# Later waits for TensorE's signals in both passes, the message kept in SBUF, and VectorE's two-SBUF reads in pieces, in a two-layer graph network

**Profile.** One profiled execution on the slowest core, in us unless ns is written; L12 is line 12 of the kernel. 1 busy time (PEld: TensorE's weight loads), 2 busy tenths in 40 slices (PEclk: granted clock), 3 DMA queues, 4 the chain that ended last, 5 costly groups with the idle time before them and its releaser, 6 DMA issues.

```text
span 2648.5 us, 37413 instructions
## 1 busy us (share of the span) xinstructions
PE 2036.3 (77%) x9234; PEld 1653.6 (62%) x9234; DVE 1456.0 (55%) x3208; ACT 1310.9 (49%) x2691; POOL 1626.2 (61%) x1689
## 2 busy tenths in 40 slices
PE   3787878787787887777547787787887778877878
PEld 2566666566665666656436666676666666666666
DVE  3355555455454554545435666666666566566666
ACT  4555555555454554545234454454454455445443
POOL 6666666666666666664466666566666666666650
PEclk9899989999899998998868999889899988889988
DMA  7788888888788887887456666666666666666662
GB/s 214 248 277 264 267 258 260 274 263 267 258 260 276 263 266 258 257 274 229 145 145 175 175 189 186 174 187 184 181 184 188 179 181 187 181 179 188 185 180 55
DMA packets 347352, 566.93 MB, mean 214 GB/s; under 512 B 48104, under 2 KB 213604, under 8 KB 347284
## 3 DMA queue, kind: packets, MB, share of 16 engines
q1 hardware_dynamic: 267098, 347.29, 43.1%
q0 software_dynamic: 79824, 218.08, 26.8%
q10 hardware_dynamic: 362, 0.85, 0.1%
HBM read 499.54 MB, written 66.49 MB: 214 GB/s over the span
## 4 chain that ended last, share of the span: by engine, by line
PE 37%; another core or an unknown queue 22%; DVE 16%; issue 14%; DVEq 5%; ACT 4%; DMA 0%; POOL 0%; ACTq 0%; POOLq 0%
PE bank L1055 10%; PE bank L999 10%; PE bank L1024 4%; PE bank L1072 4%; DVE m_lo L1325 4%; DVE sel L1250 2%; DVE m_all L1307 2%; DVEq L1269 2%; PE bank L981 2%; PE bank L896 2%; PE bank L969 2%; ACT m_all L739 1%; DVE st_n L1329 1%; PE bank L948 1%
## 5 line engine op out<-in xcount | busy, mean ns | idle before, releaser
L564 POOL DMA_INDIRECT m_all<-y_scratch,src_u x831 | 802.8, 966 | 489.5 <-DVE bank L1319 253.3
L564 POOL DMA_INDIRECT m_all<-in_x,src_p x816 | 799.4, 980 | 409.2 <-issue 218.7
L999 PE MATMUL bank<-m_all,sel 128*128 128x257 f32 x1664 | 488.5, 418 | 151.2 <-ACT m_all L739 97.9
L1055 PE MATMUL bank<-w1m_sb,e_all 128*128 128x256 f32 x2076 | 579.2, 424 | 1.9 <-issue 1.9
L1319 DVE TENSOR_TENSOR bank<-bank,m_all 128x512 f32<-128x512 f32 x416 | 289.8, 697 | 499.8 <-remote 317.2
L1072 PE MATMUL bank<-m_lo,sel 128*128 128x256 f32 x831 | 288.2, 367 | 293.4 <-DVE m_lo L1325 248.3
L999 PEld LDWEIGHTS bank<-m_all,sel 128*128 128x128 f32 x1664 | 323.3, 206 | 261.3 <-issue 162.7
L1055 PEld LDWEIGHTS bank<-w1m_sb,e_all 128*128 128x128 f32 x2076 | 426.7, 217 | 60.8 <-issue 3.3
L1024 PE MATMUL bank<-w1m_sb,ez 128*128 128x256 f32 x1248 | 364.0, 418 | 126.3 <-issue 126.1
L1072 PEld LDWEIGHTS bank<-m_lo,sel 128*128 128x128 f32 x831 | 173.0, 208 | 330.6 <-issue 263.7
L1024 PEld LDWEIGHTS bank<-w1m_sb,ez 128*128 128x128 f32 x1248 | 253.5, 209 | 189.3 <-issue 151.9
(11 more groups left out here) (176 smaller groups left out, 2028.5 us busy)
## 6 DMA issues: line engine op xcount, KB each, us to landing
e_all<-in_edge SPq DMA_DIRECT2D x416, 256.0 KB
e_all<-in_edgeT SPq DMA_DIRECT2D x208, 256.0 KB
ez<-in_edgeT SPq DMA_DIRECT2D x104, 384.0 KB
z_scratch<-zc SPq DMA_DIRECT2D x104, 384.0 KB
e_all<-z_scratch SPq DMA_DIRECT2D x104, 256.0 KB
e_all<-in_edgeT SPq DMA_DIRECT2D x104, 128.0 KB
e_all<-z_scratch SPq DMA_DIRECT2D x104, 128.0 KB
m_all<-y_scratch,src_u POOLq DMA_INDIRECT x831
```

Of the source, the lines that this page charges most:

```text
L564: pool.indirect_dma_start(out=m_sb[n % ROUND][:, t, :], out_offset=None, in_=table, in_offset=bass.IndirectOffsetOnAxis(ap=sources(g, u), ...
L999: return pe.matmul(psum[:, 0:D + 1], selection[:, u, :].bitcast(F32), m_all[:, slot, u % 2, 0:D + 1], start=(u == 0), stop=(u == TILES - 1 ...
L1055: last = pe.matmul(z_bank(s)[:, t * D:(t + 1) * D], eT_sb[s % ERING][:, k, t * P:(t + 1) * P], w1m_sb[:, k, :], start=(k == 0), stop=(k == ...
```

**Starting point.**

- median of three runs: 2651.93 us (2651.78 to 2652.29)
- profiled execution: its own time: 2650.32 us
- profiled execution: span: 2648.5 us
- busy: TensorE matmuls: 2036.3 us, 77%
- busy: GpSimd: 1626.2 us, 61%
- busy: VectorE: 1456.0 us, 55%
- busy: ScalarE: 1310.9 us, 49%
- mean granted clock of TensorE: 0.897

**Computes.**

```python
msg = relu(x[src] + edge_attr)                      # first layer (first pass over the edges)
agg = segment_sum(msg, dst)
h = x + x + agg
f = gelu(bn(h) @ W1.T + b1) @ W2.T + b2
x = layernorm(x + bn(h + f))

h = gelu((x[src] + edge_attr) @ W1m + b1m)          # second layer (second pass)
agg = segment_sum(h @ W2m + b2m, dst) / max(degree, 1)
u = gelu(agg @ W1u + b1u) @ W2u + b2u
x = layernorm(x + layer_norm(x + u) * gamma + beta)
```

**Change tried.** In the first pass ScalarE's copies of TensorE's results (`keep_two`, `keep_third`, `copy_sums`) and VectorE's addition of a group's sums come one to three slots later; TensorE sums a pair before it multiplies a tile ahead. In the second pass VectorE writes the sum of product and gathered rows to SBUF (`m_sb`) and no longer to the PSUM bank, the gelu works there, TensorE's product waits only for that addition, and high and low parts are summed six slots later where it was four; the gather of a slot waits for an addition seven slots later than before. The low part is now a subtraction of two SBUF tensors, in two pieces, written over the message (`m_low` is released before `m_all` is laid out, so both lie in one place); a selection is made in four pieces and signalled by halves. The tables of the node stages move by some slots.

```diff
...
+LAG = 6
...
+        with nc.sbuf_tensor("m_low", [P, ROUND, 2, D + 4], F32R) as m_low:
+            lo_sb = [m_low[:, s, :, 0:D] for s in range(ROUND)]
...
-        m_hi, m_lo = ([sb(f"{n}{j}", [P, 2 * D], F32R) for j in range(ZBANKS)] for n in ("m_hi", "m_lo"))
+        m_hi = [sb(f"m_hi{j}", [P, 2, D], F32R) for j in range(2 * ZBANKS)]
...
-                if j == 3 and 1 <= g <= G:
-                    sp.wait_ge(z_kept0, g)
-                    sp.wait_ge(z_kept, g)
-                    sp.dma_start(z_dram[g - 1], zc_sb[(g - 1) % 2][:]).then_inc(z_out[(g - 1) % 2], 16)
+                kept = g - 2 if j == 1 and g < G else g - 1 if j == 3 and g >= G - 1 else -1
+                if 0 <= kept < G:
+                    sp.wait_ge(z_kept0, kept + 1)
+                    sp.wait_ge(z_kept, kept + 1)
+                    sp.dma_start(z_dram[kept], zc_sb[kept % 2][:]).then_inc(z_out[kept % 2], 16)
...
-                    pool.wait_ge(added, M + n - ROUND + 1)
+
+                    pool.wait_ge(added, M + n - ROUND + LAG + 2)
...
-                if s % PAIRS == 3 and not (known(i) and ROUND * i + s < ZBANKS):
-                    act.wait_ge(pair_summed, M + ROUND * i + s - ZBANKS + 1)
-                z, hi = (a[:, tile_of(i, s) * D:2 * D] for a in (z_bank(s), m_hi[s % ZBANKS]))
-                act.activation(hi, z, ACT.Gelu).then_inc(act_high, 1)
-                act.activation(z, z, ACT.Gelu).then_inc(act_made, 1)
+                m, hi = (a[:, tile_of(i, s):2, :] for a in (m_sb[s], m_hi[s % (2 * ZBANKS)]))
+                act.activation(hi, m, ACT.Gelu).then_inc(act_high, 1)
+                act.activation(m, m, ACT.Gelu).then_inc(act_made, 1)
...
-                if j == 3 and (not known(i) or PER_ROUND * i + q < G - 1):
-                    keep_two(i, q)
+                before = (i, q - 1) if q else (i - 1, PER_ROUND - 1)
+                h = PER_ROUND * before[0] + before[1]
+                if not known(i) or 0 <= h < G - 1:
+
+                    if j == 0:
+                        keep_two(*before)
+                    if j == 1:
+                        copy_sums(0, *before)
+                    if j == (0 if known(i) and h == G - 2 else 2):
+                        keep_third(*before)
...
-                    if j == 1:
-                        put_z(i, s + 1, act_low)
                     gelu(i, s)
                     if j == 1:
-                        put_z(i, s + 2, act_low)
+                        put_z(i, s + 1, added, M)
+                        put_z(i, s + 2, added, M)
                 before = (i, q - 2) if q >= 2 else (i - 1, q - 2 + PER_ROUND)
-                if j == 0 and (not known(i) or 0 <= PER_ROUND * before[0] + before[1] < G - LAST_SUMS + 1):
+                if j == 1 and (not known(i) or 0 <= PER_ROUND * before[0] + before[1] < G - LAST_SUMS + 2):
...
+                if j % 2 == 0:
+                    pe.wait_ge(sel_made, 2 * g + j // 2 + 1)
                 if j == 0:
-                    pe.wait_ge(sel_made, g + 1)
...
-                    for part in (m_lo, m_hi):
-                        last = pe.matmul(bank[q % 2][:, 0:D], sel[q % 2][:, u, :], part[s % ZBANKS][:, t * D:(t + 1) * D],
-                                         start=(u == 2 * j + tile_of(i, s) and j == 0 and part is m_lo), stop=(u == TILES - 1 and part is m_hi),
+                    high = m_hi[s % (2 * ZBANKS)]
+                    for part in (lo_sb[s], high):
+                        last = pe.matmul(bank[q % 2][:, 0:D], sel[q % 2][:, u, :], part[:, t, :],
+                                         start=(u == 2 * j + tile_of(i, s) and j == 0 and part is not high), stop=(u == TILES - 1 and part is high),
...
-                    a = (0, 2, 1, None)[j] if known(i) and PER_ROUND * i + q == G - 1 else (0, 1, None, 2)[j]
+                    a = (0, 2, 1, None)[j] if known(i) and PER_ROUND * i + q == G - 1 else (0, 1, 2, None)[j]
+                    last = sums(i, s)
                     if a is not None:
-                        ahead(i, q, a)
-                    last = sums(i, s)
+                        last = ahead(i, q, a)
...
-                earlier = (i, s - 4) if s >= 4 else (i - 1, s - 4 + ROUND)
-                if not known(i) or 0 <= ROUND * earlier[0] + earlier[1] < M:
-                    sums_split(*earlier)
+
+                earlier = [(i, s - LAG) if s >= LAG else (i - 1, s - LAG + ROUND)]
+                if known(i):
+                    n = ROUND * i + s
+                    late = n - (M - ROUND)
+                    first, stop = (n - LAG + max(late, 0), n - LAG + late + 2) if late in (0, 1) else \
+                        (n - LAG, n - LAG + 1) if late < 0 else (n - PAIRS, n - PAIRS + 1)
+                    earlier = [divmod(k, ROUND) for k in range(first, stop) if 0 <= k < M]
+                for pair in earlier:
+                    sums_split(*pair)
                 if j < 3 and (not known(i) or i * ROUND + s < M):
-                    product(i, s, act_low)
+                    product(i, s, added, M)
...
-            def select(s, positions):
-                return dve.tensor_tensor(sel[s][:, :, 0:WIN], iota[:].unsqueeze(1).broadcast_to([P, TILES, WIN]),
-                                         positions.broadcast_to([P, TILES, WIN]), ALU.is_equal)
-
-            def selection(rel, first, i, q):
+            def select(s, positions, t0, t1):
+                return dve.tensor_tensor(sel[s][:, t0:t1, 0:WIN], iota[:].unsqueeze(1).broadcast_to([P, t1 - t0, WIN]),
+                                         positions.broadcast_to([P, t1 - t0, WIN]), ALU.is_equal)
+
+            def selection(rel, first, i, q, half):
+
 
                 h = first + PER_ROUND * i + q
-                if not (known(h) and h < 2):
+                if not half and not (known(h) and h < 2):
                     dve.wait_ge(pair_summed, PAIRS * h - PAIRS)
                 g = PER_ROUND * i + q
-                select(q % 2, rel[:, :, g:g + 1] if known(g) else rel[:, :, bass.ds(g, 1)]).then_inc(sel_made, 1)
+                for pair in (2 * half, 2 * half + 1):
+                    t0, t1 = 2 * pair, 2 * pair + 2
+                    last = select(q % 2, rel[:, t0:t1, g:g + 1] if known(g) else rel[:, t0:t1, bass.ds(g, 1)], t0, t1)
+                last.then_inc(sel_made, 1)
...
-                dve.tensor_tensor(z if in_place else m, z, m, ALU.add).then_inc(done, 1)
+                dve.tensor_tensor(m, z, m, ALU.add).then_inc(done, 1)
 
             def low_part(i, s):
                 dve.wait_ge(act_high, ROUND * i + s + 1)
                 dve.wait_ge(act_made, M + ROUND * i + s + 1)
-                lo, z, hi = (a[:, tile_of(i, s) * D:2 * D] for a in (m_lo[s % ZBANKS], z_bank(s), m_hi[s % ZBANKS]))
-                dve.tensor_tensor(lo, z, hi.bitcast(F32), ALU.subtract).then_inc(act_low, 1)
+                lo, m, hi = (a[:, tile_of(i, s):2, :] for a in (lo_sb[s], m_sb[s], m_hi[s % (2 * ZBANKS)]))
+                for t in range(2 - tile_of(i, s)):
+                    last = dve.tensor_tensor(lo[:, t, :], m[:, t, :], hi[:, t, :].bitcast(F32), ALU.subtract)
+                last.then_inc(act_low, 1)
...
-                if j == 3 and (not known(i) or 0 <= PER_ROUND * before[0] + before[1] < G - PER_ROUND):
-                    accumulate_group(0, *before, KD + 1)
+                turned = (i, q - 2) if q >= 2 else (i - 1, q - 2 + PER_ROUND)
+                if j == 0 and (not known(i) or 0 <= PER_ROUND * turned[0] + turned[1] < G - PER_ROUND):
+                    accumulate_group(0, *turned, KD + 1)
...
-                if j == 2 and (not known(i) or PER_ROUND * after[0] + after[1] < G):
-                    selection(rel_p, 0, *after)
+                if j >= 2 and (not known(i) or PER_ROUND * after[0] + after[1] < G):
+                    selection(rel_p, 0, *after, j - 2)
...
```

More of the change, by code:

```diff
@@ L42 @@
 A_AT, B_AT = 24, 30
-STAGES_A = dict(xt=-10, xc=0, h=0, f=1, z1=2, d0=1, d1=2, d2=3, g=4, z2=5, t=7, u=8, uT=9, st=11, dev0=12, dev1=13,
-                x1=14, x1T=15, xa=15, xb=16, x1Ts=17, xab=18, y0=18, y1=18, yr=20, y=22)
+STAGES_A = dict(xt=-10, xc=0, h=0, f=1, z1=2, d0=1, d1=2, d2=3, g=5, z2=6, t=9, u=10, uT=11, st=14, dev0=15, dev1=16,
+                x1=17, x1T=18, xa=18, xb=19, x1Ts=21, xab=21, y0=22, y1=22, yr=25, y=27)
 STAGES_B = dict(xa=0, xb=8, q=0, v0=3, g0=4, v1=7, g=8, w0=11, w1=12, r=13, dev0=16, dev1=17, t=20, s=21, ss=24,
@@ L55 @@
     d0=(None, None, -9, NO, NO), d1=(None, None, -8, NO, NO), d2=(None, None, -7, NO, NO),
-    g=(None, None, -8, -1, 2), z2=(None, None, -7, -1, 3), t=(None, None, -5, 0, 4), u=(None, None, -5, 0, 4),
-    uT=(None, None, -5, 0, 5), st=(None, -14, -4, 2, 6), dev0=(None, -13, -4, NO, NO), dev1=(None, -12, -3, NO, NO),
+    g=(None, None, -8, -1, 2), z2=(None, None, -7, -1, 3), t=(None, -16, -5, 0, 4), u=(None, -16, -5, 0, 4),
+    uT=(None, -15, -5, 0, 5), st=(None, -14, -4, 2, 6), dev0=(None, -13, -4, NO, NO), dev1=(None, -12, -3, NO, NO),
```

(68 more changed lines are left out.)

**Predicted.** Bound by a round trip of late TensorE signals, then by GpSimd's gathers: possible gains of 166 us and, after stretched gathers, 100 us were counted as 110 and 70, 180 us in all, giving 2472 us, range 2370 to 2610.

**Outcome.** The kernel now needs 0.66% more time.

The changed kernel takes 2679.2 us (median of 27 runs, 2642.52 to 2691.94), against 2649.18 us for the kernel before in the same rounds. The ratio of times is 1.0066, with a 95% interval of 1.0045 to 1.0086: it is 0.7% slower, where 2472 us was forecast. This ratio leaves out 9 of the 27 runs as slow ones, over 1.5% above the fastest (the median of the other 18 is 2667.6 us), while the ratio of the two medians over all runs is 1.011. The times of the changed kernel spread over 49 us, those of the kernel before over 8.5 us. The profiled execution took 2674.72 us.

What follows compares the result with a forecast made beforehand.

Steps and rivals of the forecast that it cites:

- a round trip: Both passes: no engine is full; TensorE's signals arrive 3 to 5 us after its last recorded work, stopping all engines.
- a wait which comes a slot, nearly 3 us, later finds its signal there: Both passes: each wait comes one or more slots later, one slot nearly 3 us, so most of the stop should go.
- stops that remain: Both passes: some stops remain, so 110 us and 70 us are counted, 180 us in all.
- signals that come later still: Both passes: signals may come later still when TensorE runs further ahead, leaving some stops; no separate size given.
- 110 of 166 us and 70 of 100 us: Gain counted out of gain possible: first pass 110 of 166 us, second pass 70 of 100 us.
- what takes over is GpSimd: GpSimd's two gathers bound a pair: 2.56 us where it was 2.96, second pass 2.52 us where it was 3.11.
- term for stretched gathers: Second pass: gathers beside the two-SBUF subtraction add 0.35 us a pair, leaving 2.87 us and a gain of 100 us.
- strongest way to the other side: TensorE already full beyond recorded ends; stretched gathers and VectorE's pieces add about 0.05 us a second-pass pair: 2672 us; slower 0.14.

**Why the prediction of a gain was wrong.**

The forecast was 2472 us, a gain of 180 us; the changed kernel takes 2679.2 us, 0.7% more than the kernel before by the ratio of times. The gain did not come because the stops that later waits were to cover stayed: TensorE's signals are held while GpSimd runs a burst of gathers, and GpSimd waits for those same signals. The small loss comes in the main from cutting VectorE's reads into pieces.

The prediction read the stops rightly as a round trip: TensorE's signals come 3 to 5 us after its last recorded work, all other engines stop about once a group, and TensorE stops with them. That is borne out. With GpSimd's gathers of the first pass replaced by loads of consecutive rows on SyncE's queue, the signals came on time (0.01 us) and the kernel before took 2316 us where it takes 2654 in the same rounds, with TensorE 95% busy in the first pass.

The step that failed is the next one: that a wait which comes a slot, nearly 3 us, later finds its signal there. It took the lateness for a fixed delay that slack can cover. In fact most of the late signals are held until GpSimd's burst of gathers is over and come together 1.6 to 1.9 us later; with a pause after every four gathers none came late. GpSimd's gathers wait for the same signals, directly in the first pass and through VectorE's additions in the second, so each burst of eight (about 10 us) is followed by a pause of about 1.9 us, and that is the 11.9 us of a group of the first pass, before as after. Waiting later moves nothing in this loop: with VectorE's reads back in one piece, the changed kernel, later waits and all, took 2647.6 us, only 0.2% less than the kernel before in the same rounds. The lateness grew instead: in the first pass (100 to 1000 us) the middle signal came 3.06 us late before and 4.21 us after, the 90% point 5.58 and 7.14 us. The slack was used up by matmuls that ended earlier in the burst, whose signals were held longer. In the second pass the bursts have 2 to 12 gathers where nearly all had been of 8, and the 90% point of the lateness is 7.2 us where it was 6.1; that the product, which no longer waits for the subtraction, makes them uneven by running ahead was not tested. The prediction had allowed for stops that remain, and for signals that come later still, but it counted 110 of 166 us and 70 of 100 us without a row that gives these shares: it took 86 us off, where nearly all of the 266 us had to go.

So "what takes over is GpSimd" was also wrong: GpSimd was half of the loop already. Its two gathers a pair, 2.56 us, were counted as a floor to fall to; the pause between bursts, which makes up the rest of 2.96 us, is tied to them and stays.

The term for stretched gathers was mis-sized. It put 0.35 us a pair on the second pass, from one gather beside one selection. In the pieces of the change the gather nearly kept its mean (969 ns after, 966 before, and 990 in the changed kernel with its sums turned one slot later), and with reads in one piece it took 1017 ns, 0.05 to 0.10 us a pair more than with pieces. The Trainium skill, "SBUF — State Buffer", section "SBUF: two separate sides", describes a port pair shared by VectorE and GpSimd that is locked for a whole instruction, also by a VectorE operation with two SBUF inputs when the GpSimd operation reads SBUF. If a gather counts as such, shorter reads should spare it, and the traces agree in direction: 1017 ns against 969 and 990. What the forecast did not price is that the cure costs more than the ill: with the pieces put back into one, the changed kernel took 2647.6 us, and its ratio to the kernel before fell from 1.0066 to 0.9979. The pieces are the main cause of the 0.7%, a loss that this one edit, of subtraction and selections together, more than takes back. With the sums turned one slot later, pieces kept, the kernel took 2662.9 us, a ratio of 1.0037, so the copy of the sums, one slot later while its reader stayed, may have a smaller part.

The prediction's strongest way to the other side, 2672 us, was near the measured time for reasons of which one is wrong. That TensorE's work lasts beyond its recorded ends and fills it is refuted by the matmuls it did once gathers were out of the first pass, 39% more in the same time. That stretched gathers and smaller pieces on VectorE add about 0.05 us a pair is the size that the profile of the second pass shows, though it is the pieces and not the gathers that cost. On recorded ends, the Trainium skill, "Perfetto Trace Analysis", section "Tensor Engine Instruction (MATMUL, LD_WEIGHTS)", says that the end of a TensorE instruction is estimated and that its signal travels after it. Where signals are prompt in this case the two lie 0.01 us apart, so the estimate is not what looked like lateness.

Three things stay open. What in the chip holds the signals was not tried. In the second pass before, the last packets of a burst's last gather ended 1.5 us after it, 0.1 us ahead of the release in the middle; in the first pass packets of gathers were still moving after the release in nine bursts of ten, so their end alone does not set the moment. Signals of sums that ended in the first 2.5 us of a burst of the first pass came 0.9 to 1.5 us late as well, which a hold from the later gathers on does not explain. And loading consecutive rows by another queue changes three things at once (no work on GpSimd, another queue, rows in order), so which of them frees the signals is not separated; that a pause after every four gathers frees them too, with gathers and queue unchanged, speaks for the length of the burst, or for the number of transfers under way, which the pause cuts as well.

**What to carry to other kernels.**

When several engines wake within 0.2 us of each other, look for what ended just before on every engine, GpSimd's DMAs included, and not only for whose semaphore they waited on. A late signal is covered by slack only if its delay does not depend on work that waits for the same signal; here slack lengthened the delay, and once signals were prompt the later copies and stores cost 83 us of the first pass. Cutting an instruction into pieces to spare another engine is worth pricing on both: here up to 40 us were saved on GpSimd, which had idle time to pay with, and 65 us spent on VectorE, which GpSimd and ScalarE wait for.

**What the runs showed of the hardware.**

- TensorE's semaphore updates were held from about the fifth gather of a GpSimd burst on in the second pass before (0 of 39 on time 5.0 to 6.25 us into it, 24 of 31 between 2.5 and 5.0 us), and from the fourth in the first pass after (0 of 23 on time at 3.75 to 5.0 us), until 1.6 to 1.9 us after its last one. The 90% points of the lateness were 5.6 to 7.2 us, the longest 7.1 us before and 10.0 us after (100 to 1000 and 1500 to 2500 us). With bursts of four none was held.
- ScalarE's and VectorE's updates were not held meanwhile: 183 recorded ones of the kernel before came 0.01 us late in the middle, and one over 1 us.
- Without gathers the first pass moved 369 GB/s and kept the full clock of TensorE; with them 265 GB/s and a clock of 0.92.
- A gather takes 0.95 us on GpSimd and 0.30 us to the next, and took 0.03 to 0.05 us more on the mean where VectorE read two SBUF tensors in instructions of 0.68 us rather than in two of 0.43 us. Beside a subtraction of two SBUF tensors 196 of 437 gathers took over 1.05 us, beside one of a PSUM and an SBUF tensor 5 of 451.
